# Query and key rows cut into 16 and 2, and the rows of negated maxima sent from ScalarE's queue, in a two-layer transformer kernel

## The chip, the cores and the metric

The kernel runs on one core of one Trainium2 chip. The metric is the device time of one execution in microseconds (us). TensorE (PE) multiplies, VectorE (DVE), ScalarE (ACT) and GpSimd (POOL) do the rest, SyncE (SP) only issues DMAs.

## What is computed

Two transformer blocks, one after the other, on `x` of 8 batches x 256 tokens x 288 channels, with 16 heads of 18 values (`DH = 18`). In the first ("layer 0") the 16 heads of a token attend to each other (`nthk`, with k over heads); the second ("layer 1") is ordinary attention over tokens, with q and k normalized per head:

```
# layer 0                                            # layer 1
qkv = modulate(layernorm(x)) @ W + b                 qkv = modulate(rmsnorm(x)) @ W.T + b
attn = einsum('nthd,ntkd->nthk', q*scale, k)         q, k = rmsnorm(q), rmsnorm(k);  q = q*DH**-0.5
attn = softmax(attn)                                 attn = softmax(einsum('bhqd,bhkd->bhqk', q, k))
out = einsum('nthk,ntkd->nthd', attn, v)             o = einsum('bhqk,bhkd->bhqd', attn, v)
x = x + gate * (out reordered @ W2 + b2)             x = x + gate * (o @ W2 + b2)
x = x + gate * mlp(modulate(layernorm(x)))           x = x + gate * mlp(modulate(rmsnorm(x)))
```

In both layers the kernel subtracts the maximum of the scores before the exponential.

## The kernel before

Work goes batch by batch through a pipeline of steps. In a step, each engine works on up to five batches at once (class `Stages`): `n` is normalized, `a` has its q and k made, `b` its maxima, `c` its scores, exponentials and products with v, `t` its projection. The order within a step is written out by hand on each engine, in 16 slots (`s` in `range(SLOTS)`); all engines wait on semaphores for each other, and each works strictly in its own order. After the attention steps of a layer come its MLP steps.

**The stack.** Scores need more precision than one pass of TensorE in fp32r gives, so q and k are each divided into a high and a low part (`qk_hi`, `qk_lo`), and the products hi*hi, hi*lo and lo*hi are made in one matmul by stacking the parts along the contraction: `stack` (a view of `big`) holds for each parity of a batch and each side (0 is q, 1 is k) three groups of 18 partitions, one for each part, for 16 heads x 256 tokens. Rows 54 to 61 hold masks (loaded once, line 464: 8 partitions to 8 partitions), and row `KSUM` = 96 on q's side holds the negated maxima, so that a matmul over 97 rows gives scores less their maxima.

**How it is filled** (batch `a`). TensorE transposes q and k rows in three units (`heads_transpose`, line 1184): units 0 and 1 hold 7 + 7 heads of q and of k as 126 partitions x 512 columns, unit 2 the last two heads. ScalarE scales them into `qk_y` (line 666), VectorE rounds them to `qk_hi` (line 950), GpSimd subtracts to `qk_lo` (line 525). SP then moves them: `stack_rows` (line 342) issues three DMAs for each side, each from 126 partitions (18 values x 7 heads) of 2 KB to 18 partitions, and `stack_tail` (line 358) six for the last two heads, each of 36 pieces of 1 KB to 18 partitions. All twelve count on one semaphore, `stack_in`. Side 0 may be overwritten only when the scores of batch `c`, of the same parity, have been read: the wait on `st_ps`, after 16 heads in layer 0 and 14 in layer 1 (the tail then waits for 16).

**Who waits for it.** TensorE's first maxima product of a batch: `max_scores_tok` (line 1216, matmul line 1225) at slot 2 of the next step in layer 0, `max_scores` (line 1206, matmul line 1212) at slot 4 in layer 1. VectorE reduces the maxima, ScalarE negates them (lines 687, 693), and SP moves the result into row 96 in two halves of 8 KB: `max_row_tok` (line 392) in layer 0, `max_row` (line 374) in layer 1. TensorE's score products (lines 1236 and 1267) wait for these rows on `maxrow_in`. In layer 0 the two issues stand in SP's order between the six large transfers and the six tails; in layer 1 the two halves stand ahead of the stack of that step.

In layer 1 q and k are first normalized: ScalarE squares the rows, VectorE sums them per head (`head_sums`, line 911) and makes the reciprocal root in a chain of 12 short instructions (`rsqrt_heads`, line 925), and GpSimd multiplies (`qk_norm`, line 510). In layer 0, v goes through DRAM in another order: `v_to_dram` and `v_to_groups` (lines 379, 384), behind the tails on SP.

Of the kernel before, what the change touches and what calls it, by code (L numbers as in the profile page):

```python
# [6 lines left out]
F32 = mybir.dt.float32  # L7
# [7 lines left out]
P = 128  # L15
NB = 8
FREE = 2
TOK = 256
# [8 lines left out]
BH = 7  # L27
BLK = BH * DH
TAILH = H - 2 * BH
TAIL = BLK - TAILH * DH  # L30
# [6 lines left out]
STACK_DMAS = 12  # L37
# [104 lines left out]
def build(nc, A, out):  # L142
    with ExitStack() as ctx:  # L143
# [10 lines left out]
        qk_gain = sb("qk_gain", [P, 2, 2])  # L154
# [75 lines left out]
        of_unit = lambda bank, m: ps[:, bank, :].rearrange("p (a c r) -> p a c r", a=2, r=2)[:, :, :, m - window(m)]  # L230
        v_rows = sq[:, :].rearrange("p (t d) -> p t d", t=NT)
# [75 lines left out]
        def _(sp):  # L307
# [34 lines left out]
            def stack_rows(B, side, free):  # L342
# [15 lines left out]
            def stack_tail(B, free):  # L358

                made = B.n * 3 + 3  # L360
                wait(sp, st_ps, free)
                sp.wait_ge(qkhi_done, made)
                hi = qk_hi[TAIL:BLK, 2, :, :].bitcast(F32)
                lo = qk_lo[TAIL:BLK, 2, :, :].bitcast(F32)
                to = lambda r, side: stack[DH * r:DH * r + DH, B.par, side, 2 * BH:H, :].bitcast(F32)
# [26 lines left out]
            def max_row_tok(B):  # L392

                sp.wait_ge(negmax_done, B.n * 2 + 2)
                for half in range(2):
                    sp.dma_start(stack[KSUM:KSUM + 1, B.par, 0, 8 * half:8 * half + 8, :].bitcast(F32),
                                 negmax_tok[64 * half:64 * half + 64, :].bitcast(F32)).then_inc(maxrow_in[half], 16)

            def attention(layer):
                def step(k, i):  # L400
                    st = Stages(layer, k, i)

                    if layer == 1 and st.has_c:
                        max_row(st.c, 1)
                    if st.has_c:
                        load_gate(st.c, 0)
                    if layer == 1 and st.has_b:
                        max_row(st.b, 0)
# [7 lines left out]
                    if layer == 0 and st.has_b:  # L416
                        max_row_tok(st.b)
                    if st.has_a:
                        stack_tail(st.a, st.c.n * H + H if st.has_c else 0)
# [63 lines left out]
        def _(pool):  # L483
# [26 lines left out]
            def qk_norm(B, t):  # L510

                m = B.n - NB
                pool.wait_ge(rs_chain, (m + 1) * 12)
                for side in range(2):
                    row = qk_row[:, t, side * D:side * D + 2 * BLK].rearrange("p (b d h) -> p b d h", b=2, d=DH)
                    r = rs[:, t, side * H:side * H + 2 * BH].rearrange("p (b h) -> p b h", b=2)
                    for b in range(2):
                        pool.tensor_tensor(row[:, b, :, :], row[:, b, :, :],
                                           r[:, b, :].unsqueeze(1).to_broadcast([P, DH, BH]), ALU.mult)
                    row = qk_row[:, t, side * D + 2 * BLK:(side + 1) * D].rearrange("p (d h) -> p d h", d=DH)  # L520
                    r = rs[:, t, side * H + 2 * BH:(side + 1) * H]
                    last = pool.tensor_tensor(row, row, r.unsqueeze(1).to_broadcast([P, DH, TAILH]), ALU.mult)
                last.then_inc(norm_done, 1)

            def qk_low(B, unit):
                rows = BLK
                pool.wait_ge(qkhi_done, B.n * 3 + (unit + 1))
                pool.tensor_tensor(qk_lo[0:rows, unit, :, :], qk_y[0:rows, unit, :, :],  # L528
                                   qk_hi[0:rows, unit, :, :].bitcast(F32), ALU.subtract).then_inc(qklo_done, 1)
# [98 lines left out]
        def _(act):  # L628
# [23 lines left out]
            def qk_out(B, t, side):  # L652
                act.wait_ge(qk_ps, B.n * 4 + (2 * t + side + 1))
                if t == 0 and side == 0:
                    wait(act, qkt_ps, B.n * 3)
                bank = BANK_A[side]
                act.activation(qk_row[:, t, side * D:(side + 1) * D], ps[:, bank, 0:D], ACT.Copy
                               ).then_inc(row_done, 1)
# [882 lines left out]
```

## Time and profile before

| | |
|---|---|
| median of 3 runs | 1052.61 us (1051.66 to 1054.73) |
| profiled execution, its own time | 1051.26 us |
| its span, first to last instruction | 1049.5 us |
| mean granted TensorE clock | 0.886 of full speed |
| TensorE busy, matmuls / weight loads | 817.5 us (78%) / 711.9 us (68%) |
| VectorE, ScalarE, GpSimd busy | 514.5, 387.2, 397.1 us |
| DMA packets | 67740, 61.00 MB |

Layer 0's attention runs from about 50 to 385 us of the span, layer 1's from about 565 to 885, each followed by its MLP. A busy share says little in such a pipeline: what matters is on what TensorE waits, and since when that has been under way. The views used below are the list of waits (who waited for whom), the timeline (instructions in order of time, neighbours of one form merged), and windows (busy time of each engine in a stretch, with TensorE's granted clock, the busy share of the 16 DMA engines, and what they moved).

### The profile page before, as it was taken

How to read it: one execution, taken by the hardware profiler on the slowest of the kernel's cores; microseconds unless marked ns; L12 is line 12 of the kernel's file. 1: busy time of each engine (PE TensorE's matmuls, PEld its weight loads, DVE VectorE, ACT ScalarE, POOL GpSimd, SP SyncE). 2: the span in 40 equal slices, each digit the busy share in tenths (PEclk: the TensorE clock that was granted, in tenths of full speed). 3: DMA queues.
4: the chain of work that ended last, by engine and by line, in shares of the span. 5: the costliest groups of instructions: out<-in, count | busy, mean ns of one | idle time of the engine just before them, and what ended most of it. 6: DMA issues, size and time to landing. Idle time of an engine off the chain costs nothing. (4 is left out here: it accounts for less than half of the span.)

```text
span 1049.5 us, 15414 instructions
## 1 busy us (share of the span) xinstructions
PE 817.5 (78%) x5592; PEld 711.9 (68%) x5592; DVE 514.5 (49%) x1167; ACT 387.2 (37%) x901; POOL 397.1 (38%) x479
## 2 busy tenths in 40 slices
PE   2686797887977967799983567877977686789997
PEld 0346686776876847799982445666856564689997
DVE  3354524524423435455656456666765453445552
ACT  2122533423423354223422236445654455222321
POOL 8122313313212114555556215534542311355653
PEclk9798988988988988899995579889988897699999
DMA  7535225225134150000200232123213303000002
GB/s 244 183 69 97 62 37 97 50 48 97 37 61 89 21 141 12 7 7 12 85 2 22 45 75 63 31 57 74 49 27 74 75 2 136 6 7 7 12 7 96
DMA packets 67740, 61.00 MB, mean 58 GB/s; under 512 B 37864, under 2 KB 52712, under 8 KB 67408
## 3 DMA queue, kind: packets, MB, share of 16 engines
q1 hardware_dynamic: 67664, 60.01, 24.1%
q8 instruction: 45, 0.74, 0.3%
q14 instruction: 31, 0.25, 0.1%
HBM read 26.14 MB, written 4.76 MB: 29 GB/s over the span
## 5 line engine op out<-in xcount | busy, mean ns | idle before, releaser
L1412 PE MATMUL ps<-hs,big 128*128 128x256 f32 (+1 forms) x1008 | 130.5, 288 | 7.8 <-POOL hs L507 6.4
L1412 PEld LDWEIGHTS ps<-hs,big 128*128 128x128 f32 (+1 forms) x1008 | 127.0, 197 | 9.1 <-issue 8.0
L965 DVE TENSOR_REDUCE mx<-ps 128x2 f32<-128x512 f32 x128 | 85.7, 687 | 88.6 <-PE ps L1212 88.3
L711 ACT ACTIVATE prob<-ps 128x512 f32<-128x512 f32 x128 | 76.2, 597 | 130.2 <-PE ps L1267 130.1
L1166 PE MATMUL ps<-wqkv,hs 128*128 128x288 f32 (+1 forms) x672 | 114.6, 329 | 9.8 <-DVE hs L902 3.3
L533 POOL TENSOR_TENSOR o_lo<-o_y,o_hi 128x256 fp32r<-128x256 f32 x64 | 48.0, 750 | 196.0 <-DVE o_hi L984 196.0
L1236 PE MATMUL ps<-big 97*128 97x256 f32 x256 | 81.5, 456 | 50.4 <-DMA big<-negmax_tok 50.1
L1425 PE MATMUL ps<-big,g_hi 128*128 128x288 f32 x576 | 119.1, 301 | 1.8 <-issue 1.8
L1166 PEld LDWEIGHTS ps<-wqkv,hs 128*128 128x128 f32 (+1 forms) x672 | 107.2, 217 | 15.0 <-ACT y L647 5.8
L780 ACT ACTIVATE g_y<-ps 128x256 f32<-128x256 f32 x144 | 54.9, 384 | 166.6 <-PE ps L1412 159.6
L703 ACT ACTIVATE prob<-ps 128x256 f32<-128x256 f32 x128 | 49.0, 384 | 160.2 <-PE ps L1236 154.9
L569 POOL TENSOR_TENSOR g_lo<-g_y,g_hi 128x768 fp32r<-128x768 f32 x48 | 88.9, 1854 | 38.6 <-DVE g_hi L1044 38.6
L1236 PEld LDWEIGHTS ps<-big 97*128 97x128 f32 x256 | 62.8, 307 | 58.2 <-DMA big<-negmax_tok 52.9
L1212 PE MATMUL ps<-big 96*128 96x256 f32 x256 | 61.5, 335 | 51.8 <-DMA big<-qk_lo 49.8
L973 DVE TENSOR_REDUCE mx_tok<-ps 128x2 f32<-128x256 f32 x128 | 54.4, 426 | 89.4 <-PE ps L1225 86.1
L1425 PEld LDWEIGHTS ps<-big,g_hi 128*128 128x128 f32 x576 | 94.0, 193 | 2.2 <-issue 2.2
L528 POOL TENSOR_TENSOR qk_lo<-qk_y,qk_hi 126x512 fp32r<-126x512 f32 x48 | 61.5, 1282 | 86.8 <-DVE qk_hi L959 86.8
L1425 PE MATMUL ps<-big,g_lo 128*128 128x288 f32 x288 | 85.9, 298 | 0.0
L1212 PEld LDWEIGHTS ps<-big 96*128 96x128 f32 x256 | 47.0, 230 | 56.4 <-DMA big<-qk_lo 51.5
L647 ACT ACTIVATE y<-ps,mod 128x256 f32<-128x256 f32 (+1 forms) x96 | 46.9, 560 | 82.1 <-PE ps L1154 82.1
L1225 PE MATMUL ps<-big 96*128 96x256 f32 x256 | 76.1, 435 | 0.9 <-DMA big<-qk_lo 0.6
L539 POOL TENSOR_TENSOR x_sb<-x_sb,res 128x288 f32<-128x288 f32 x32 | 26.1, 814 | 114.8 <-DVE res L993 114.8
(109 smaller groups left out, 1487.9 us busy)
## 6 DMA issues: line engine op xcount, KB each, us to landing
big<-qk_hi SPq DMA_DIRECT2D x64, 252.0 KB
big<-qk_lo SPq DMA_DIRECT2D x32, 252.0 KB
ada_w<-in_ada_w SPq DMA_DIRECT2D x2, 2976.0 KB, 10.4
gate<-gates_scratch SPq DMA_DIRECT2D x32, 144.0 KB, 3.3
stage<-in_w SPq DMA_DIRECT2D x6, 576.0 KB, 7.5
stage<-in_wqkv SPq DMA_DIRECT2D x6, 432.0 KB, 6.8
stage<-in_w SPq DMA_DIRECT2D x6, 432.0 KB, 4.3
x_sb<-in_x SPq DMA_DIRECT2D x4, 576.0 KB, 8.3
```

The lines of the kernel that those rows point to most:

```text
L528: pool.tensor_tensor(qk_lo[0:rows, unit, :, :], qk_y[0:rows, unit, :, :], qk_hi[0:rows, unit, :, :].bitcast(F32), ALU.subtract).then_inc(q ...
L569: pool.tensor_tensor(g_lo[:, B.par, 3 * j:3 * j + 3, :], g_y[:, par, :, :], g_hi[:, B.par, 3 * j:3 * j + 3, :].bitcast(F32), ALU.subtract) ...
L711: act.activation(prob[:, h % (2 * GH), :, :].rearrange("p a t -> p (a t)"), ps[:, BANK_ST[h % 2], :], ACT.Exp).then_inc(exp_done, 1)
L780: act.activation(g_y[:, (B.par + j) % 2, m % 3, :], ps[:, BANK_F1[m % 3], 0:TOK], func).then_inc(gelu_done, 1)
L965: dve.tensor_reduce(mx[:, :, h], ps[:, BANK_MAX[h % 2], :].rearrange("p (a t) -> p a t", a=NT), AX.X, ALU.max).then_inc(max_done, 1)
L973: dve.tensor_reduce(mx_tok[:, m::SLOTS], of_unit(BANK_MAX[m % 2], m), AX.X, ALU.max).then_inc(max_done, 1)
L1166: ins = pe.matmul(ps[:, bank, 0:D], hs[0:rows, B.par, a, tok], w[0:rows, b, cols], start=(n == 0), stop=(n == len(passes) - 1))
L1212: ins = pe.matmul(ps[:, BANK_MAX[h % 2], t * TOK:(t + 1) * TOK], q[:, t * P:(t + 1) * P], k, start=True, stop=True)
L1225: ins = pe.matmul(ps[:, BANK_MAX[m % 2], half * TOK:(half + 1) * TOK].rearrange("p (c r) -> p c r", r=2), by_group(KSUM, B.par, 0, g), by_ ...
L1236: ins = pe.matmul(ps[:, BANK_ST[m % 2], half * TOK:(half + 1) * TOK].rearrange("p (c r) -> p c r", r=2), by_group(KSUM + 1, B.par, 1, g), ...
L1412: ins = pe.matmul(ps[:, BANK_F1[m % 3], 0:TOK], w1[0:rows, b, cols], hs[0:rows, B.par, a, :], start=(n == 0), stop=(n == len(passes) - 1))
L1425: ins = pe.matmul(ps[:, BANK_F2[t], 0:D], g[:, B.par, m, tok], w2[:, w, m, :], start=(n == 0), stop=(n == 3 * NM - 1))
```

## The change

The 18 values of a head are divided into 16 and 2. Units 0 and 1 now hold the first 16 values of all 16 heads of q and of k, as 128 partitions x 512 columns (16 values x 8 heads, two halves); unit 2 holds the last 2 values of q and of k in 64 partitions x 256 columns. The column order of the weights becomes two blocks of 8 heads, and ScalarE's copy of q or k out of PSUM becomes two instructions, so that the first 16 values of everything stand together in `qk_row` and the rest behind them.

In the stack, the three parts now occupy partitions 0 to 47 in groups of 16, and 48 to 53 in groups of 2. SP issues six transfers from 128 partitions to 16 partitions, and then, in place of the six tails, twelve transfers from 16 partitions (1 KB each) to one partition. A side's first transfer waits in both layers for 16 heads of batch `c`. The rows of negated maxima are issued by ScalarE, right behind the instruction that made them.

VectorE sums the squares of 16 values in one instruction and adds the squares of the other two in a second one, whose result a thirteenth link of the chain takes in.

```diff
-BH = 7
-BLK = BH * DH
-TAILH = H - 2 * BH
-TAIL = BLK - TAILH * DH
+BH = H // 2
+DM = 16
+DR = DH - DM
+REST = 4 * P
...
-STACK_DMAS = 12
+STACK_DMAS = 6 + 6 * DR
...
-                hi = qk_hi[0:BLK, side, :, :].rearrange("p a t -> p (a t)").bitcast(F32)
-                lo = qk_lo[0:BLK, side, :, :].rearrange("p a t -> p (a t)").bitcast(F32)
+                hi = qk_hi[:, side, :, :].rearrange("p a t -> p (a t)").bitcast(F32)
+                lo = qk_lo[:, side, :, :].rearrange("p a t -> p (a t)").bitcast(F32)
...
-                    to = stack[DH * r:DH * r + DH, B.par, side, 0:2 * BH, :].rearrange("d (h a) t -> d h (a t)", a=2)
+                    to = stack[DM * r:DM * r + DM, B.par, side, :, :].rearrange("d (h a) t -> d h (a t)", a=2)
...
+            def stack_rest(B):
...
-                sp.dma_start(to(0, 0), hi[:, 0, :]).then_inc(stack_in[B.par], 16)
-                sp.dma_start(to(0, 1), hi[:, 1, :]).then_inc(stack_in[B.par], 16)
-                sp.dma_start(to(1, 0), hi[:, 0, :]).then_inc(stack_in[B.par], 16)
-                sp.dma_start(to(2, 1), hi[:, 1, :]).then_inc(stack_in[B.par], 16)
-                sp.wait_ge(qklo_done, made)
-                sp.dma_start(to(2, 0), lo[:, 0, :]).then_inc(stack_in[B.par], 16)
-                sp.dma_start(to(1, 1), lo[:, 1, :]).then_inc(stack_in[B.par], 16)
-
-            def max_row(B, half):
-                sp.wait_ge(negmax_done, B.n * 2 + (half + 1))
-                sp.dma_start(stack[KSUM:KSUM + 1, B.par, 0, 8 * half:8 * half + 8, :].bitcast(F32),
-                             negmax[:, half, :].bitcast(F32)).then_inc(maxrow_in[half], 16)
+                for part in (qk_hi, qk_lo):
+                    if part is qk_lo:
+                        sp.wait_ge(qklo_done, made)
+                    for side in range(2):
+                        for r in range(3):
+                            if (r == (2 if side == 0 else 1)) == (part is qk_lo):
+                                for e in range(DR):
+                                    row = 3 * DM + DR * r + e
+                                    sp.dma_start(stack[row:row + 1, B.par, side, :, :].bitcast(F32),
+                                                 part[REM * side + H * e:REM * side + H * e + H, 2, 0, :].bitcast(F32)
+                                                 ).then_inc(stack_in[B.par], 16)
...
-                        full = H if layer == 0 else 2 * BH
-                        stack_rows(st.a, 0, st.c.n * H + full if st.has_c else 0)
+                        stack_rows(st.a, 0, st.c.n * H + H if st.has_c else 0)
...
+                made = ps[:, bank, 0:D].rearrange("p (b x) -> p b x", b=2)
+                act.activation(qk_row[:, t, 2 * P * side:2 * P * (side + 1)].rearrange("p (b x) -> p b x", b=2),
+                               made[:, :, 0:P], ACT.Copy)
+                act.activation(qk_row[:, t, REST + REM * side:REST + REM * (side + 1)].rearrange(
+                    "p (d h b) -> p b d h", d=DR, b=2), made[:, :, P:].rearrange("p b (d h) -> p b d h", d=DR),
+                    ACT.Copy).then_inc(row_done, 1)
...
+            def max_row(B, half):
+
+                act.wait_ge(negmax_done, B.n * 2 + (half + 1))
+                src = negmax_tok[64 * half:64 * half + 64, :] if B.layer == 0 else negmax[:, half, :]
+                act.dma_start(stack[KSUM:KSUM + 1, B.par, 0, 8 * half:8 * half + 8, :].bitcast(F32), src.bitcast(F32)
+                              ).then_inc(maxrow_in[half], 16)
...
                             negate_max_tok(st.b)
+                            max_row(st.b, 0)
...
+                            max_row(st.b, 1)
                         if layer == 1 and st.has_c and s == 4:
                             negate_max(st.c, 1)
+                            max_row(st.c, 1)
                         if layer == 1 and st.has_b and s == 12:
                             negate_max(st.b, 0)
+                            max_row(st.b, 0)
...
+                dve.tensor_reduce(ss[:, t, :].rearrange("p (c h) -> p c h", c=4),
+                                  sq[:, 0:REST].rearrange("p (c d h) -> p c h d", c=4, d=DM), AX.X, ALU.add)
+                rest = sq[:, REST:REST + 2 * REM].rearrange("p (s d h b) -> p d s h b", s=2, d=DR, b=2)
+                last = dve.tensor_tensor(ss_rem[:, t, :].rearrange("p (s b h) -> p s h b", s=2, b=2),
+                                         rest[:, 0], rest[:, 1], ALU.add)
...
+                rows = P if unit < 2 else 2 * REM
+                for half in range(2 if unit < 2 else 1):
+                    lo = 2 * P * unit + half * P if unit < 2 else REST
```

SP's queue in a full step of layer 0, before: the second side of the stack, the two halves of the row, the tails (L366 to L372), v.

```order
L356 DMA big<-qk_hi 18x7x512 [waits qkhi_done]
L356 DMA big<-qk_hi 18x7x512
L356 DMA big<-qk_lo 18x7x512 [waits qklo_done]
L396 DMA big<-negmax_tok 1x64x32 [waits negmax_done]
L396 DMA big<-negmax_tok 1x64x32
L366 DMA big<-qk_hi 18x2x256 [waits qkhi_done,st_ps]
L367 DMA big<-qk_hi 18x2x256
L368 DMA big<-qk_hi 18x2x256
L369 DMA big<-qk_hi 18x2x256
L371 DMA big<-qk_lo 18x2x256 [waits qklo_done]
L372 DMA big<-qk_lo 18x2x256
L381 DMA v_scratch<-sq 128x2x288 [waits v_done]
```

The same place now:

```order
L359 DMA big<-qk_hi 16x8x512 [waits qkhi_done]
L359 DMA big<-qk_hi 16x8x512
L359 DMA big<-qk_lo 16x8x512 [waits qklo_done]
L373 DMA big<-qk_hi 1x16x256 [waits qkhi_done]
L373 DMA big<-qk_hi 1x16x256 x7
L373 DMA big<-qk_lo 1x16x256 [waits qklo_done]
L373 DMA big<-qk_lo 1x16x256 x3
L379 DMA v_scratch<-sq 128x2x288 [waits v_done]
```

The wait for `negmax_done` is gone from SP, twelve short transfers stand where six tails stood, and v's transfer is behind them.

SP's queue at the start of a layer-1 step, before: the second half of the row of `c`, the gate, the first half of the row of `b`, then the stack of `a`.

```order
L376 DMA big<-negmax 1x8x256 [waits negmax_done]
L338 DMA gate<-gates_scratch 128x288 [waits f2g_done]
L376 DMA big<-negmax 1x8x256 [waits negmax_done]
L356 DMA big<-qk_hi 18x7x512 [waits qkhi_done,st_ps]
L356 DMA big<-qk_hi 18x7x512
L356 DMA big<-qk_lo 18x7x512 [waits qklo_done]
```

The same place now:

```order
L341 DMA gate<-gates_scratch 128x288 [waits f2g_done]
L359 DMA big<-qk_hi 16x8x512 [waits qkhi_done,st_ps]
L359 DMA big<-qk_hi 16x8x512
L359 DMA big<-qk_lo 16x8x512 [waits qklo_done]
```

Neither half of the row is ahead of the stack any more; the wait for `st_ps` stays, and its value is now that of 16 heads.

ScalarE in a full step of layer 0 now (before, the two DMAs were not there, and these rows were otherwise the same):

```order
L711 ACTIVATE lnsum<-ps 128x256 [waits recip_done,sum_ps]
L714 ACTIVATE recip<-lnsum 128x256 [waits oy_done,ln_done]
L678 ACTIVATE negmax_tok<-mx_tok 128x32 [waits maxrow_in0,maxrow_in1,max_done]
L684 DMA big<-negmax_tok 1x64x32 [waits negmax_done] x2
L711 ACTIVATE lnsum<-ps 128x256 [waits recip_done,sum_ps]
L714 ACTIVATE recip<-lnsum 128x256 [waits oy_done,ln_done]
```

The two issues stand between the negation and the next group's logarithm.

## Rows read from the trace of the kernel before

**Rows 1.** Waits, whole span: waiter, releaser, us in total, times, longest.
```profile
PE ps L1236 <- DMA big<-negmax_tok: 50.1, 8, 7.4
PE ps L1212 <- DMA big<-qk_lo: 49.8, 8, 8.8
```

**Rows 2.** Timeline of SP's queue, a layer-0 step: start, us, line, tiles, count.
```profile
158.07 1.65 SPq L356 DMA_DIRECT2D big<-qk_hi  x2
...
165.08 1.15 SPq L396 DMA_DIRECT2D big<-negmax_tok  x2
...
170.47 0.75 SPq L372 DMA_DIRECT2D big<-qk_lo  x1
```

**Rows 3.** Timeline of TensorE, layer 0: start, us, line, form, count, idle before.
```profile
140.99 1.22 PE L1225 MATMUL ps<-big 96*128 96x256 f32 x4
...
173.22 1.32 PE L1236 MATMUL ps<-big 97*128 97x256 f32 x4 [6.86 <-DMA big<-negmax_tok]
...
181.74 1.22 PE L1225 MATMUL ps<-big 96*128 96x256 f32 x4
```

**Rows 4.** Windows: busy by engine, then granted clock, DMA share, GB/s.
```profile
20.00:24.00 4.00, 4.00 (x6) 0.37 (x4) 3.41 (x4) 1.17 (x1) 2.16 (x1) 1.00 0.44 52
...
37.00:43.00 6.00, 1.51 (x6) 1.10 (x6) 2.90 (x11) 0.61 (x2) 0.90 (x2) 0.58 1.01 433
...
165.00:169.00 4.00, 1.36 (x10) 0.96 (x8) 3.90 (x8) 0.85 (x3) 1.99 (x2) 1.00 0.61 121
```

**Rows 5.** Timeline, the last layer-0 step.
```profile
363.71 1.17 SPq L396 DMA_DIRECT2D big<-negmax_tok  x2
...
366.23 1.24 PE L1236 MATMUL ps<-big 97*128 97x256 f32 x4 [1.24 <-DMA big<-negmax_tok]
```

**Rows 6.** Issues of lines 396 and 356: duration ns min/median/max.
```profile
L396 SPq DMA_DIRECT2D big<-negmax_tok x16: 516/592/727, 86.8 to 364.3; - x16
...
L356 SPq DMA_DIRECT2D big<-qk_hi x64: 758/786/1480, 55.0 to 824.5; - x64
```

**Rows 7.** Timeline of SP's queue and of TensorE, layer 1.
```profile
676.70 0.65 SPq L376 DMA_DIRECT2D big<-negmax  x1
677.45 1.64 SPq L356 DMA_DIRECT2D big<-qk_hi  x2
...
679.90 0.40 PE L1267 MATMUL ps<-big 97*128 97x256 f32 x2
...
694.03 1.22 PE L1212 MATMUL ps<-big 96*128 96x256 f32 x4 [4.99 <-DMA big<-qk_lo]
...
821.17 1.64 SPq L356 DMA_DIRECT2D big<-qk_hi  x2
...
837.34 1.22 PE L1212 MATMUL ps<-big 96*128 96x256 f32 x4 [7.50 <-DMA big<-qk_lo]
```

**Rows 8.** Timeline of SP's queue and of VectorE, second step of layer 1.
```profile
604.23 1.61 SPq L356 DMA_DIRECT2D big<-qk_hi  x2
...
602.28 0.42 DVE L959 CAST qk_hi<-qk_y 126x512 fp32r<-126x512 f32 x1
```

**Rows 9.** Timeline of SP's queue and of TensorE, start of layer 0.
```profile
54.97 1.71 SPq L356 DMA_DIRECT2D big<-qk_hi  x2
...
71.97 1.35 PE L1225 MATMUL ps<-big 96*128 96x256 f32 x4 [0.64 <-DMA big<-qk_lo]
...
80.78 1.62 SPq L356 DMA_DIRECT2D big<-qk_hi  x2
...
102.32 1.18 PE L1225 MATMUL ps<-big 96*128 96x256 f32 x4
```

**Rows 10.** Windows after two waits of TensorE in layer 1.
```profile
694.00:702.00 8.00, 7.57 (x40) 5.26 (x40) 5.87 (x18) 2.38 (x6) 0.73 (x1) 0.62 0.07 11
621.70:629.00 7.30, 7.26 (x39) 5.36 (x40) 4.51 (x13) 1.70 (x4) 0.00 (x0) 0.54 0.00 0
```

**Rows 11.** Groups of instructions, ScalarE: ScalarE's copy of q or k.
```profile
L657 ACT ACTIVATE qk_row<-ps 128x288 f32<-128x288 f32 x64 | 23.5, 411 | 17.7 <-PE ps L1166 12.4 <-POOL x_sb L575 5.2
```

More of the change, by code:

```diff
@@ L230, in build @@
         of_unit = lambda bank, m: ps[:, bank, :].rearrange("p (a c r) -> p a c r", a=2, r=2)[:, :, :, m - window(m)]
+        of_side = lambda tile, unit: (tile[:, unit, :, :].rearrange("p a t -> p (a t)") if unit < 2
+                                      else tile[0:2 * REM, 2, 0, :])
         v_rows = sq[:, :].rearrange("p (t d) -> p t d", t=NT)
@@ L390, in v_to_groups @@
                              v_dram[B.par].rearrange("(j g) (h d) -> h j g d", j=TG, h=H)).then_inc(v_in[B.par], 16)
[L392 to L397, printed above, removed]
             def attention(layer):
@@ L512, in qk_norm @@
                 m = B.n - NB
-                pool.wait_ge(rs_chain, (m + 1) * 12)
+                pool.wait_ge(rs_chain, (m + 1) * 13)
                 for side in range(2):
-                    row = qk_row[:, t, side * D:side * D + 2 * BLK].rearrange("p (b d h) -> p b d h", b=2, d=DH)
-                    r = rs[:, t, side * H:side * H + 2 * BH].rearrange("p (b h) -> p b h", b=2)
+                    row = qk_row[:, t, 2 * P * side:2 * P * (side + 1)].rearrange("p (b d h) -> p b d h", b=2, d=DM)
+                    r = rs[:, t, side * H:(side + 1) * H].rearrange("p (b h) -> p b h", b=2)
                     for b in range(2):
                         pool.tensor_tensor(row[:, b, :, :], row[:, b, :, :],
[L519 to L522, printed above, removed]
+                                           r[:, b, :].unsqueeze(1).to_broadcast([P, DM, H // 2]), ALU.mult)
+                    row = qk_row[:, t, REST + side * REM:REST + (side + 1) * REM].rearrange("p (d h b) -> p d h b", d=DR, b=2)
+                    last = pool.tensor_tensor(row, row, r.rearrange("p b h -> p h b").unsqueeze(1)
+                                              .to_broadcast([P, DR, H // 2, 2]), ALU.mult)
                 last.then_inc(norm_done, 1)
             def qk_low(B, unit):
-                rows = BLK
                 pool.wait_ge(qkhi_done, B.n * 3 + (unit + 1))
-                pool.tensor_tensor(qk_lo[0:rows, unit, :, :], qk_y[0:rows, unit, :, :],
-                                   qk_hi[0:rows, unit, :, :].bitcast(F32), ALU.subtract).then_inc(qklo_done, 1)
+                pool.tensor_tensor(of_side(qk_lo, unit), of_side(qk_y, unit), of_side(qk_hi, unit).bitcast(F32),
+                                   ALU.subtract).then_inc(qklo_done, 1)
             def o_low(B, g):
@@ L915, in head_sums @@
                     wait(dve, norm_done, m * NT)
-                for side in range(2):
-                    dve.tensor_reduce(ss[:, t, side * H:side * H + 2 * BH].rearrange("p (b h) -> p b h", b=2),
-                                      sq[:, side * D:side * D + 2 * BLK].rearrange("p (b d h) -> p b h d", b=2, d=DH),
-                                      AX.X, ALU.add)
-                    last = dve.tensor_reduce(ss[:, t, side * H + 2 * BH:(side + 1) * H],
-                                             sq[:, side * D + 2 * BLK:(side + 1) * D].rearrange("p (d h) -> p h d", d=DH),
-                                             AX.X, ALU.add)
+                dve.tensor_reduce(ss[:, t, :].rearrange("p (c h) -> p c h", c=4),
[3 more added lines that the diff above has]
+                                         rest[:, 0], rest[:, 1], ALU.add)
                 last.then_inc(ss_done, 1)
@@ L935, in link @@
                         head_max(*between.pop(0))
-                    dve.wait_ge(rs_chain, m * 12 + chain[0])
+                    dve.wait_ge(rs_chain, m * 13 + chain[0])
+                link(dve.tensor_tensor(ss[:, :, :], ss[:, :, :], ss_rem[:, :, :], ALU.add))
                 link(dve.tensor_scalar(ss[:, :, :], ss[:, :, :], EPS1 * EPS1, None, ALU.max))
@@ L950, in qk_high @@
             def qk_high(B, unit):
-                rows = BLK
                 dve.wait_ge(qky_done, B.n * 3 + (unit + 1))
@@ L958, in qk_high @@
                         dve.wait_ge(stack_in[other], stack_count(B, -1))
-                dve.tensor_copy(qk_hi[0:rows, unit, :, :], qk_y[0:rows, unit, :, :]).then_inc(qkhi_done, 1)
+                dve.tensor_copy(of_side(qk_hi, unit), of_side(qk_y, unit)).then_inc(qkhi_done, 1)
             def head_max(B, h):
@@ L1099, in _ @@
             dve.tensor_copy(qk_gain[:, 1, 0:1], gains[:, 2:3])
+            dve.tensor_copy(qk_gain[0:REM, 1, 2:3], gains[0:REM, 2:3])
+            dve.tensor_scalar(qk_gain[REM:2 * REM, 1, 2:3], gains[REM:2 * REM, 3:4], float(DH) ** 0.5, None, ALU.mult)
             dve.tensor_scalar(qk_gain[:, 1, 1:2], gains[:, 3:4], float(DH) ** 0.5, None, ALU.mult).then_inc(gain_set, 1)
@@ L1195, in heads_transpose @@
                 bank = BANK_A[unit % 2]
-                for half in range(2):
-                    if unit < 2:
-                        lo, rows = unit * D + half * BLK, BLK
-                    else:
-                        lo, rows = (half + 1) * D - BLK, BLK
+                rows = P if unit < 2 else 2 * REM
+                for half in range(2 if unit < 2 else 1):
+                    lo = 2 * P * unit + half * P if unit < 2 else REST
                     for t in range(NT):
```

32 lines of the change are left out of this document (8 added, 24 removed).

## The prediction

> **What bounds the kernel now.** The sum is made against the profiled execution: 1051.26 us with a span of 1049.5, 1.35 us below the median of 1052.61; I add the change in span to 1051.3. A difference of 0.3% (3 us) is about what runs of this kernel can tell from none.
>
> I read the list of waits first. TensorE works in order, and DMAs end only two kinds of its idle time: eight waits for the row of negated maxima in layer 0, and eight for the stack in layer 1 [rows 1]. The timeline of a layer-0 step shows the first. SP issues the six large stack transfers from 158.07, the two 8 KB rows at 165.08, the six tails until 171.2 [rows 2]. TensorE stands still until 173.22, when the rows have landed, and reaches the batch's first maxima product at 181.74, with no wait for the stack there; one step before, that product started at 140.99 [rows 3]. So a period is 40.7 us: 17.1 from this product to the first stack issue, 23.7 from there to the next one. The stack has slack in it, the row has none.
>
> Why is the row late? In the last layer-0 step nothing stands ahead of it in SP's queue: issued at 363.71, TensorE goes on at 366.23, 2.5 us [rows 5]; in the full step 8.1 us. The 5.6 us between them are the stack's data ahead of it.
>
> In layer 1 the stack itself is waited for: from first issue to product 16.6 us (677.45 to 694.03) in one step and 16.2 (821.17 to 837.34) in the last [rows 7]; I take 16.3. Almost all of that is transfer. Six of 126 x 2 KB and six of 36 x 1 KB are 1.77 MB; the windows show 121 GB/s while they run, at a DMA share of 0.61, 9.8 of 16 engines [rows 4]: 14.6 us, plus 0.8 of issue [rows 6], which leaves 0.9 of latency.
>
> **What sets 121 GB/s** decides this change. The three windows of rows 4 differ in destination: 18 partitions here; 8 partitions (the masks, 20:24) with 52 GB/s on 7.0 busy engines; 128 partitions with 433 GB/s on 16. Per busy engine that is 12.3, 7.4 and 27 GB/s, so an engine's own limit isn't it. Per destination partition it is 6.7 and 6.5 where few are written: the narrow end sets the rate. The Trainium skill has such a rule ("SBUF — State Buffer", section "Door 1: The DMA port swizzle"): bandwidth goes by how many of 16 ports the partitions reach, partitions 0 to 15 reach four, and it lists 104 GB/s for them. It speaks against this change: by it a large transfer would take 2.52 us, and the sum below would be 4 us higher.
>
> **Large transfers** [rows 4, 6]. Six of 256 KB (262,144 B) to 16 partitions, at 6.7 GB/s for each, 107 GB/s: 2.45 us, 14.7 us for six; before, 258,048 B at 121 took 2.13, 12.8 for six. Bounds: engine-limited at 433 GB/s, 0.6 us each, where issuing (0.59) sets the pace; and the 52 GB/s of the masks, which I exclude since twice the partitions are written. I take 2.45, from the nearest row.
>
> **Row transfers.** The six tails (1.8 us) go; twelve transfers of 16 KB come, each into one partition. No row shows this. At one partition's share, 6.7 GB/s, each would take 2.4 us. But the second negmax row of rows 5 had 1.9 us from its issue to TensorE's start; less 0.59 of issue and 0.9 of latency, 8 KB took at most 0.4 us, so 16 KB at most 0.8. Below, issuing allows 0.59 [rows 6]. I take 0.61, the rate of four partitions, 27 GB/s: 7.3 us for twelve. The Trainium skill's table in the same section has 27.6 GB/s for partitions 0 to 3, which would be 0.59.
>
> **The stack in all.** 0.6 issue (taken as the first of rows 6, a transfer from 64 partitions to one, not as the second, 0.79), 0.9 latency, 14.7 and 7.3: 23.5 us from first issue to first product, against 16.3. That is 7.2 us more for each batch.
>
> **The extra wait in layer 1.** Side 0 may be issued after 16 heads of the batch before, not 14. Now SP issues at 677.45, held by the negmax wait ahead of it (676.70); the sixteenth head's scores run from 679.90 for 0.4 us [rows 7]. So 2.85 us later, in five batches; in batch 2, where no projection stands between, I reckon 1.3. Batch 1 gains: no scores are waited for, and SP no longer waits for negmax: it issued at 604.23, while qk_hi was ready at 602.70 [rows 8]: -1.5. Layer 1: 8 x 7.2 + 5 x 2.85 + 1.3 - 1.5 = 71.7 us.
>
> **Layer 0.** SP's six issues and twelve more (18 x 0.59 = 10.6) are hidden by 22 us of transfer. The row, on ScalarE's queue, passes the backlog: it lands 2.5 to 8.1 us after its issue, and the wait at 173.22 shrinks or goes. But then the stack is late: 17.1 + 23.5 = 40.6 against the period of 40.7. **The saved wait reappears at the maxima product, and the gain is nothing** for five batches. Batch 0 had no slack (issued 54.97, product 71.97 after a 0.64 us wait for the DMA [rows 9]): +7.2. Batch 1 had 21.5 us (80.78 to 102.32), and the last batch, whose step has as little work around it, is reckoned like it: +2 each. Layer 0: +11.
>
> **Clock.** After the 8.6 us wait TensorE ran at a mean grant of 0.54 for 7.3 us, after one of 5 us at 0.62 for 8 [rows 10]: both mostly the 1.2 GHz level. Lost time is 0.46 x 7.3 = 3.4 and 0.38 x 8 = 3.0. Layer 1's waits grow, so 0.4 x 8 = +3.
>
> **The rest, together.** ScalarE's copy of qk becomes two instructions, bounded by once more 0.41 us [rows 11], four per batch, 26 us on an engine idle for 60% of the span; its two DMA issues (0.6 each) stand ahead of exps and logarithms that have slack. One more link in the reciprocal chain (0.2 us), fewer transposes and a smaller third unit cost or give under 1 us in the two start-up steps where nothing covers them. v_scratch goes out behind the rows, some 8 us later; it has about that much cover, and nothing of it is in the sum.
>
> **Sum:** 1051.3 + 71.7 + 11 + 3 = 1137 us.
>
> **Rivals.**
> *The engines were the limit after all.* The slowest dimensions were 126 and 18, now 128 and 16. For: the share of 0.61 shows some nine engines at work before, and 16 could give more. The Trainium skill's page "DMA: Bandwidth & Descriptors" (section "Why a DMA increments its semaphore by 16 and not by 1") has the rule: as many engines, up to 16, as divide both slowest dimensions, 9 before and 16 after; the trace's share agrees with the 9. Against: 7.4 GB/s per engine in the masks' window. Then issuing sets the pace, 18 x 0.59 + 0.9 + 0.6 = 12.1 us for the stack, 4.2 less. Layer 1: -34 + 14 = -20; layer 0: 7 x 5.6 of row wait and 4 for batch 0, -43, and some 1.5 us of low clock each, -10: 978 us. It decides for a faster kernel where the stack takes under about 18.6 us: with x us more than now, 9x + 14 balances 7 x (7.3 - x) at x = 2.3.
> *The rows overlap* with each other or the end of the large transfers, costing half or less: stack 19.5 us, x = 3.2, 9 x 3.2 + 14 - 7 x 4.1 = +14: 1065 us. For: consecutive rows go to different partitions. Against: every one is behind the same queue's data.
> *The rows are slower*, 0.8 us each as rows 5 allow: 2.3 us more in 15 batches, +35: 1172 us.
>
> **How the numbers follow.** Forecast 0.60; rows overlap 0.13; engines 0.14; rows slower 0.10; things cancel to within 0.3%, 0.03. Faster 0.14, same 0.03, slower 0.83. The forecast's own range is 1115 to 1160 (2.45 by 5%, 0.59 to 0.7 per row); taking in the overlap case and most of the slower one, the range is 1055 to 1175.
>
> **What would show it.** Right: about 105 GB/s at a DMA share near 1.0 while the large transfers run, 23 to 24 us from first issue to maxima product in both layers, TensorE's waits for negmax_tok mostly gone and new ones at the maxima products of layer 0, waits of some 15 us in layer 1, a layer-0 period near 41 us and a layer-1 period near 46. Wrong: 150 GB/s or more in that window, a stack under 19 us, or a layer-0 period under 38.

## The result and the profile after

| | before | after |
|---|---|---|
| median of 4 runs each | 1053.13 us | 1157.39 us (1156.18 to 1161.42) |
| ratio, 95% interval | | 1.0996 [1.0965, 1.1028] |
| profiled execution, its span | 1049.5 us | 1155.8 us, itself 1157.61 |
| mean granted clock of TensorE | 0.886 | 0.851 |

The change makes the kernel 10% slower. The list of waits, to be read against rows 1 (waiter, releaser, us in total, times, longest):

```profile
PE ps L1204 <- DMA big<-qk_lo: 101.2, 8, 16.8
PE ps L1228 <- DMA big<-negmax_tok: 86.5, 8, 13.2
...
PE ps L1217 <- DMA big<-qk_lo: 5.1, 1, 5.1
PE ps L1259 <- DMA big<-negmax: 4.0, 1, 4.0
```

The wait for the stack in layer 1 has doubled, from 49.8 to 101.2 us, as forecast. But the wait for the row of maxima in layer 0, which was to shrink or go, has grown from 50.1 to 86.5. The timeline of a layer-0 step, of SP and ScalarE's queue, then of TensorE, beside rows 2 and 3:

```profile
179.47 1.25 SPq L359 DMA_DIRECT2D big<-qk_hi  x2
180.76 0.60 SPq L359 DMA_DIRECT2D big<-qk_lo  x1
181.41 1.25 SPq L359 DMA_DIRECT2D big<-qk_hi  x2
182.71 0.60 SPq L359 DMA_DIRECT2D big<-qk_lo  x1
183.35 5.34 SPq L373 DMA_DIRECT2D big<-qk_hi  x8
188.74 2.48 SPq L373 DMA_DIRECT2D big<-qk_lo  x4
191.26 0.58 SPq L379 DMA_DIRECT2D v_scratch<-sq  x1
```

```profile
186.38 0.23 ACT L678 ACTIVATE negmax_tok<-mx_tok 128x32 fp32r<-128x32 f32 x1
186.64 1.12 ACTq L684 DMA_DIRECT2D big<-negmax_tok  x2
```

```profile
200.06 1.33 PE L1228 MATMUL ps<-big 97*128 97x256 f32 x4 [12.25 <-DMA big<-negmax_tok]
...
209.25 1.10 PE L1217 MATMUL ps<-big 96*128 96x256 f32 x4
```

ScalarE issues the two halves of the row at 186.64, at once, while SP is in the middle of its twelve short transfers. They land between 198.5 and 200.0 (the trace's semaphore events), behind the six large transfers, whose landings are 2.3 us apart from 183.7 to 195.2, and in the middle of the short ones, which land until 201. TensorE has then stood still for 12.25 us, where rows 3 have 6.86, and when it gets to the next maxima product at 209.25 the stack has long been there.

The packets say the same. The trace keeps ScalarE's DMAs as a queue of their own, apart from SP's. The row's packets on that queue, 128 bytes each, do not start before 193.80, 7.2 us after the issue, and the last packet of the large transfers, 2 KB each on SP's queue, has started at 193.38. From then on the row's packets and those of the short transfers start side by side.

Windows in which the large transfers run, against the third of rows 4 (granted clock, DMA share, GB/s are the last three columns), and a window behind a layer-1 wait, against rows 10:

```profile
182.00:194.00 12.00, 5.81 (x47) 4.78 (x45) 7.46 (x19) 4.14 (x11) 4.91 (x7) 0.94 1.10 115
704.00:716.00 12.00, 6.32 (x55) 5.21 (x53) 5.21 (x16) 7.23 (x21) 2.16 (x6) 0.95 1.09 114
```

```profile
767.70:775.70 8.00, 7.11 (x40) 4.81 (x40) 6.20 (x17) 2.81 (x7) 0.73 (x1) 0.68 0.00 1
```

All sixteen engines count as busy, and they move 114 to 115 GB/s. A layer-1 step, against rows 7:

```profile
746.03 1.24 SPq L359 DMA_DIRECT2D big<-qk_hi  x2
...
749.26 1.51 SPq L359 DMA_DIRECT2D big<-qk_lo  x1
...
755.88 2.49 SPq L373 DMA_DIRECT2D big<-qk_lo  x4
```

```profile
767.72 1.22 PE L1204 MATMUL ps<-big 96*128 96x256 f32 x4 [12.98 <-DMA big<-qk_lo]
```

**Where the 106 us of span are.** TensorE's first maxima product of the first batch comes 9.5 us later (81.51 for 71.97): 5.3 of it is the stack, 4.2 an earlier part, most of it a wait of TensorE for VectorE in the start-up, which the change doesn't touch (22.8 us for 19.2; SP's first stack issue came between 55.0 and 58.9 in versions with the geometry before, and between 55.7 and 59.2 in those with the new one). From there to the last batch's product, layer 0 takes 309.2 us for 270.8: +38.4. To layer 1's first product another 6.5, in which lies the first batch's stack. Layer 1, first to last product, 303.0 for 249.7: +53.3. After it the changed kernel takes 1.5 us less (210.7 for 212.2).

### The profile page after: what moved, and what is told of

Same layout as the page of the kernel before. It is cut to its first block and busy times, and to the rows that moved or that the text cites. A ratio compares the mean times of both kernels' runs of the same rounds, so it can differ in the third digit from the quotient of the medians.

```text
span 1155.8 us, 15462 instructions
## 1 busy us (share of the span) xinstructions
PE 820.5 (71%) x5560; PEld 713.3 (62%) x5560; DVE 516.1 (45%) x1147; ACT 386.0 (33%) x949; POOL 389.9 (34%) x479
## 5 line engine op out<-in xcount | busy, mean ns | idle before, releaser
L1228 PE MATMUL ps<-big 97*128 97x256 f32 x256 | 81.2, 455 | 86.8 <-DMA big<-negmax_tok 86.5
L1204 PE MATMUL ps<-big 96*128 96x256 f32 x256 | 61.5, 335 | 102.3 <-DMA big<-qk_lo 101.2
L1160 PE MATMUL ps<-wqkv,hs 128*128 128x288 f32 (+1 forms) x672 | 118.8, 338 | 9.6 <-ACT y L630 3.5
L1160 PEld LDWEIGHTS ps<-wqkv,hs 128*128 128x128 f32 (+1 forms) x672 | 111.5, 226 | 14.6 <-ACT y L630 6.2
L511 POOL TENSOR_TENSOR qk_lo<-qk_y,qk_hi 128x512 fp32r<-128x512 f32 (+1 forms) x48 | 52.6, 1098 | 97.7 <-DVE qk_hi L949 97.7
```

The source lines that it names most:

```text
L511: pool.tensor_tensor(of_side(qk_lo, unit), of_side(qk_y, unit), of_side(qk_hi, unit).bitcast(F32), ALU.subtract).then_inc(qklo_done, 1)
L1160: ins = pe.matmul(ps[:, bank, 0:D], hs[0:rows, B.par, a, tok], w[0:rows, b, cols], start=(n == 0), stop=(n == len(passes) - 1))
L1204: ins = pe.matmul(ps[:, BANK_MAX[h % 2], t * TOK:(t + 1) * TOK], q[:, t * P:(t + 1) * P], k, start=True, stop=True)
L1228: ins = pe.matmul(ps[:, BANK_ST[m % 2], half * TOK:(half + 1) * TOK].rearrange("p (c r) -> p c r", r=2), by_group(KSUM + 1, B.par, 1, g), ...
```

## The experiments

The time from the first stack issue to the maxima product is read in a layer-1 step in which TensorE waits for it, "stack" below. It is 16.6 us before [rows 7] and 21.7 in the changed kernel (746.03 to 767.72). "Before" is 1054.56 us in the runs of e1 to e4, 1053.49 for e5 to e7, 1053.27 for e8 to e10.

**e1_row_act: only the row's queue.** The kernel before, with the changed kernel's `max_row` on ScalarE.

```diff
-                    if layer == 0 and st.has_b:
-                        max_row_tok(st.b)
...
                             negate_max_tok(st.b)
+                            max_row(st.b, 0)
+                            max_row(st.b, 1)
```

> The kernel before, with only the rows of negated maxima sent from ScalarE's queue. Theory A (a transfer starts behind all that was issued before it, on whichever queue): in layer 0 the row gains nothing, TensorE's wait for negmax_tok stays at 50 us in total or grows by the tails now ahead of it, up to 1.8 us a batch, to 50 to 62 us; layer 1 gains what SP was held for negmax, at most 2 us a batch. Time 1040 to 1060 us. Theory B (ScalarE's queue passes SP's backlog, as the prediction had it): the wait for negmax_tok falls to about 20 us, 4.4 us less in seven batches, since here the stack has slack; with layer 1's gain 1010 to 1025 us.

1044.04 us, ratio 0.9899 [0.9856, 0.9942]. Its waits:

```profile
PE ps L1229 <- DMA big<-negmax_tok: 53.2, 8, 7.7
PE ps L1205 <- DMA big<-qk_lo: 26.4, 8, 8.5
```

Theory A holds. In layer 0 the row gains nothing from the other queue (53.2 us, 50.1 before), and layer 0, first to last product, is 5.2 us longer. Layer 1 is 17 us shorter. Its stacks take as long as before (16.5 us on the mean, 16.4 before) and are issued sooner, since SP no longer stands at the wait for negmax: its period, the mean of the last six, is 33.4 us, not 35.9. So this half of the change, alone, is worth 1%.

The semaphore events tell where the order lies. A row is moved in 16 parts. In the kernel before, 7 of the first half's landed at 166.8, 1.7 us after the issue, and the other 9 at 172.7, though all came from one issue on SP's queue. In e1 it is 7 at 173.2 and 9 from 179.1 on, issued at 171.36 on ScalarE's. The large transfers there keep nine engines busy (share 0.61, rows 4; each shows nine events when it lands, in the changed kernel sixteen). Parts on the other seven pass; parts on the nine wait behind what those engines have, **whichever queue it came from**. In the changed kernel the large transfers use all sixteen, and all 16 parts of the row land together, at 198.5 or later; the row's transfer is the same one, so the early seven were no property of it. The packets in e1 agree: of the row's 128 on ScalarE's queue, 56 start between 172.8 and 173.8 and 72 between 177.9 and 178.8. The per-engine order is inferred from these counts; the trace doesn't name the engine of a part, nor does it tell whether the engine itself keeps the order or what hands it its packets.

**e2_geometry: only the division into 16 and 2.** The changed kernel, rows back on SP.

```diff
+                    if layer == 0 and st.has_b:
+                        max_row(st.b, 0)
+                        max_row(st.b, 1)
...
                             negate_max_tok(st.b)
-                            max_row(st.b, 0)
-                            max_row(st.b, 1)
```

> The changed kernel with the rows of negated maxima back on SP, in the old places: the geometry alone. Theory A (one order over both queues): in layer 0 the row is issued as early as ScalarE makes it, ahead of the twelve transfers into one partition instead of behind six of them, lands some 3 us sooner, and TensorE's wait for negmax_tok falls from 86.5 us to about 60 to 65; layer 1 stays within 2 us a batch, since the wait for 16 heads hides the one for negmax. Time 1128 to 1140 us, faster than the changed kernel by about 2%. Theory B (the queue decides, and ScalarE's is only a slow one): TensorE's wait falls further, to 7 us a batch as before, 1110 to 1120 us. Theory C (neither queue nor order matters): 1155 us.

1149.73 us, ratio 1.0904 [1.0863, 1.0944]. The time is in none of the three ranges; it is nearest to C's 1155. The waits, of which one of 9.8 us is listed without a releaser, though it stands before the same product and is as long as the ones before and after it (9.7 and 9.8):

```profile
PE ps L1230 <- DMA big<-negmax_tok: 60.9, 7, 11.5
...
PE ps L1230 <- issue: 9.8, 1, 9.8
```

So TensorE's wait for the row is 70.7 us, 16 less than in the changed kernel, and not 60 to 65 as A had it; it has not fallen to B's 7 us a batch either. What A says of the order is borne out: on SP, issued at 183.13 ahead of the short transfers, the two halves landed between 191.9 and 193.6, right behind the last large one (191.2). In that step TensorE goes on 18.7 us after the first stack issue (174.98 to 193.71), in the changed kernel 20.6 (179.47 to 200.06).

Of the 16 us only 8 are gained: from first to last product layer 0 takes 300.9 us for 309.2. The rest shows as longer work at a lower clock. TensorE's busy time in these two stretches, for the same matmuls, is 230.6 us at a mean grant of 0.82 here and 222.4 us at 0.84 in the changed kernel (the changed kernel first). Why the clock is lower is open.

```profile
81.51:390.71 309.20, 222.42 (x1379) 201.33 (x1380) 109.44 (x267) 97.71 (x277) 61.80 (x72) 0.84 0.57 58
77.78:378.66 300.88, 230.55 (x1378) 208.59 (x1379) 109.38 (x267) 96.77 (x277) 61.64 (x72) 0.82 0.53 59
```

Layer 1 has a period of 44.3 us here and 44.4 in the changed kernel: behind the wait for 16 heads, SP's wait for negmax cost nothing any more. The geometry with its wait, then, is the loss, and the row's new place adds 8 us to it.

**e3_wait16: only the wait for 16 heads.**

```diff
-                        full = H if layer == 0 else 2 * BH
+                        full = H
```

> The kernel before, with one wait changed: in layer 1 the first side of the stack is issued after 16 heads of batch c, not 14. As predicted for the change: 2.85 us in five batches and 1.3 in one, 15.5 us in all, 1068 us, with the wait for qk_lo in layer 1 growing from 50 to 62 to 66 us. Rival: issuing later is made good, because the transfers then meet fewer others, and nothing is lost: 1053 us. The measured layer-1 period of the changed kernel (8.4 us over the one before, 5.3 of it in the stack) speaks for 3 us a batch in all seven, 1070 to 1074 us.

1068.88 us, ratio 1.0133 [1.0093, 1.0174]: +14.3, where the prediction's two terms make 15.5. The waits for qk_lo are 65.1 us. The rival is out, and so is the 3 us in all seven batches (1070 to 1074 us).

**e7_half_rest: the price of a short transfer.** The last value of each head stays at home.

```diff
-STACK_DMAS = 6 + 6 * DR
+STACK_DMAS = 6 + 6
...
-                                for e in range(DR):
+                                for e in range(1):
```

> The changed kernel with six of the twelve transfers into one partition left out: the last of the 18 values of each head is not sent, so scores lack it. This prices a row transfer. Theory A (each costs about 0.5 us of transfer, one after the other, as their landings in the changed kernel suggest): six less take 3 us from the stack, in layer 1 3 us from each of eight batches, in layer 0 the row of maxima, issued behind six of them, comes up to 1.5 to 3 us sooner; 1157 - 24 - 15 = 1118 us, between 1110 and 1128. Theory B (they overlap with the large transfers or with each other, and the last large one sets the end): 1150 to 1157 us. Theory C (0.8 us each, as the prediction's slower case had it): 1085 to 1100 us.

1116.48 us, ratio 1.0583 [1.0535, 1.0630], 41 us below the changed kernel; stack 18.6 us. Its waits:

```profile
PE ps L1204 <- DMA big<-qk_lo: 76.7, 8, 13.3
PE ps L1228 <- DMA big<-negmax_tok: 72.6, 8, 10.9
```

Six transfers less take 3.1 us from the stack: 0.5 us each, one after the other. A holds; overlap (B) and 0.8 us (C) don't.

**e4_spread18: where the rows lie.** The kernel before; value d of part r goes to partition 5d+r, the masks to 5j+3. Count, size and engines of the transfers stay.

```diff
+spread = lambda r, n: slice(r, r + STEP * (n - 1) + 1, STEP)
...
-                    to = stack[DH * r:DH * r + DH, B.par, side, 0:2 * BH, :].rearrange("d (h a) t -> d h (a t)", a=2)
+                    to = stack[spread(r, DH), B.par, side, 0:2 * BH, :].rearrange("d (h a) t -> d h (a t)", a=2)
```

> The kernel before, with each part's 18 rows of the stack put at every fifth partition (value d of part r at partition 5d+r, masks at 5j+3), so that each transfer writes 18 partitions that reach over 0 to 87 in place of 18 that stand side by side. Nothing else is changed. Theory A (where the destination lies sets the rate): the large transfers take 1.1 us or less each, with the DMA share still at 0.6 or below, the stack 9 to 11 us from first issue to product in place of 16.3, layer 1's waits for qk_lo fall by 5 us a batch or more, layer 0's for negmax_tok by 3 to 4.5: 960 to 1000 us. Theory B (each destination partition takes 6.7 GB/s, wherever it lies) and Theory C (the number of engines, nine here, sets the rate): 121 GB/s as before, 1053 us.

990.56 us, ratio 0.9399 [0.9365, 0.9433]. Windows and waits:

```profile
154.00:158.00 4.00, 4.00 (x33) 3.38 (x33) 2.91 (x7) 2.74 (x7) 2.32 (x3) 1.00 0.58 181
644.00:649.00 5.00, 4.66 (x40) 4.21 (x43) 4.36 (x13) 3.10 (x7) 2.06 (x3) 1.00 0.57 186
```

```profile
PE ps L1237 <- DMA big<-negmax_tok: 23.3, 8, 3.9
...
PE ps L1213 <- DMA big<-qk_lo: 19.8, 8, 5.3
```

Eighteen rows as before, moved by nine engines as before (share 0.57), now go at 181 to 186 GB/s instead of 121 to 130, and both waits fall by more than half. The stack takes 12.6 us, longer than A's 9 to 11. B and C are out: the rate is a matter of which partitions are written.

**e5_spread16: the same in the changed kernel.** `DM * r:DM * r + DM` becomes `spread(r, DM)`, the short ones write partitions 80 to 82 and 85 to 87, and the masks lie at 5j+3.

> The changed kernel with its stack rows put at every fifth partition, as in the spread version of the kernel before: the transfers of 128 to 16 partitions write partitions 5d+r, each of the twelve others one partition behind them. Theory A (two limits: where the destination lies, and the engines that a transfer uses, each engine at some 20 GB/s as in the spread version of the kernel before, 180 GB/s on nine): with 16 engines the large transfers take 0.8 to 1.2 us, six of them 5 to 7 us in place of 14; the twelve row transfers stay at 0.6 us each; stack 13.5 to 15.5 us from first issue to product in place of 21.5. Time 1045 to 1075 us: much faster than the changed kernel, and no better than the kernel before, for the twelve rows and the wait for 16 heads stay. Theory B (the spread only helped because more than 16 partitions were written, or is worth nothing with 16 engines): 110 GB/s as now, 1157 us. Theory C (port and engine limits go away and the row transfers overlap too): stack 11 to 12 us, 1020 to 1035 us.

1020.83 us, ratio 0.9695 [0.9655, 0.9734]: below the range of A, and 137 us below the changed kernel.

```profile
648.00:652.00 4.00, 4.00 (x40) 3.28 (x40) 2.61 (x9) 2.72 (x8) 2.16 (x6) 1.00 1.05 221
```

```profile
PE ps L1205 <- DMA big<-qk_lo: 41.3, 8, 7.4
...
PE ps L1229 <- DMA big<-negmax_tok: 19.6, 8, 3.5
```

Large transfers land 1.16 us apart, not 2.3; the stack takes 14.0 us, as A had it (13.5 to 15.5). The time is the one C named (1020 to 1035), but C's stack of 11 to 12 us is not there. A's time was too high because I had not given layer 0 its whole gain: the wait for the row falls from 86.5 to 19.6 us. Against e4 this version still loses 30 us, with the stack 1.4 us longer, the twelve short transfers in it, and the wait for 16 heads.

**e8_step3 and e9_step2: distance, or groups?** The changed kernel, with parts at every third and every second partition (in e9 the short transfers and the masks lie on odd partitions from 33 on).

```diff
-                    to = stack[DM * r:DM * r + DM, B.par, side, :, :].rearrange("d (h a) t -> d h (a t)", a=2)
+                    to = stack[r:r + 3 * (DM - 1) + 1:3, B.par, side, :, :].rearrange("d (h a) t -> d h (a t)", a=2)
```

```diff
+                    first = (0, 1, 32)[r]
+                    to = stack[first:first + 2 * (DM - 1) + 1:2, B.par, side, :, :].rearrange("d (h a) t -> d h (a t)", a=2)
```

> The changed kernel with the three parts of the stack interleaved, value d of part r at partition 3d+r (0 to 47), the rest as it was. A large transfer took 2.3 us to 16 partitions side by side and 1.16 us to every fifth partition. Theory A (it is the distance between them, or how far they reach): every third is nearly as good as every fifth or lies between, 1.2 to 1.6 us, and better than every second. Theory B (partitions share ways in, in groups, and the group that gets most of a transfer's rows sets its time): the time is that of the fullest group, and it does not fall evenly with the distance. The Trainium skill ("SBUF — State Buffer", section "Door 1: The DMA port swizzle") lists the groups: four neighbours and the four that lie 32 above share a port. By that list, the fullest port gets 4 rows of 16 side by side, 3 of 16 at every third partition, and 2 at every second or fifth. With the two measured times as the ends (4 rows 2.3 us, 2 rows 1.16 us, 0.58 us a row), every third takes 1.7 us, the stack 18 us, and the time 1085 to 1105 us (from 1157 at 2.3 us and 1021 at 1.16 us, 119 us for each us). Theory A in the same way: 1025 to 1075 us.

> The changed kernel with the parts of the stack at every second partition: part 0 at 0, 2, .., 30, part 1 at 1, 3, .., 31, part 2 at 32, 34, .., 62, the short transfers and the masks on odd partitions from 33 on. Theory A (distance or reach): closer together than every third, so slower than that: 1.6 to 2 us for a large transfer, 1075 to 1120 us. Theory B (the fullest group sets the time, as listed in the Trainium skill's "SBUF — State Buffer", section "Door 1: The DMA port swizzle"): two rows in the fullest, as at every fifth: 1.16 us, 1018 to 1030 us, and faster than every third by some 70 us.

Every third: 1120.99 us, ratio 1.0633 [1.0602, 1.0665]. Every second: 1039.44 us, 0.9859 [0.9833, 0.9884]. Windows of both, a row each:

```profile
723.00:731.00 8.00, 6.19 (x54) 5.07 (x53) 4.97 (x15) 5.71 (x18) 2.17 (x6) 1.00 1.08 136
```

```profile
667.00:672.00 5.00, 5.00 (x48) 4.28 (x47) 3.62 (x13) 3.34 (x10) 2.16 (x6) 1.00 1.07 222
```

The wider spacing is the slower one by 8%, so neither distance nor reach sets the rate; A is out. B has the order right, and both times came out above its ranges, by 16 and 9 us (landings 1.98 and 1.28 us apart, where I had 1.7 and 1.16).

**e10_mix: a version better than both kernels.** e4 with the rows of layer 1 on ScalarE's queue; **e6_spread18_act** has them there in both layers.

> The kernel before with the spread stack and, besides, the rows of negated maxima from ScalarE's queue: the two parts that each made it faster, together. If their gains add: SP is not held by negmax in layer 1, 1.5 to 2.5 us a batch there, 10 to 15 us below the spread version alone, 975 to 982 us; TensorE's wait for the stack in layer 1 falls from 20 us to 5 or 10. Rival: with the stack at 12.6 us TensorE's own work is the period of layer 1 and an earlier issue gives nothing: 988 to 992 us.

> The kernel before with the spread stack, the rows of maxima on SP in layer 0, where they stand ahead of the tails, and on ScalarE's queue in layer 1, where they held SP: the better half of each of the two spread versions. From their maxima products: layer 0 takes 244.7 us from the first to the last with the rows on SP and 249.2 with them on ScalarE, layer 1 218.0 and 210.0. If both halves hold together, 978 to 983 us, 0.3 to 0.7% below the better of the two. Rival: layer 1 gains only what layer 0 lost, 985 to 990 us.

e6: 985.23 us, 0.9352 [0.9317, 0.9387], less than expected of it: its rows of layer 0 stand behind the tails again (25.4 us of waits). e10: 984.06 us, 0.9334 [0.9312, 0.9356], by the medians 6.5 us below e4, and not to be told from e6. Its layer 0 takes 244.7 us from first to last product and layer 1 210.5, as put together; the time is between the two expectations.

## Why the prediction was right, and where it was wrong

**The total was near, by errors that in part cancel, which is luck.** Forecast 1137 in a range of 1055 to 1175, measured 1157.39. By parts: layer 1 with the clock 75 us forecast, some 58 found (6.5 + 53.3 - 1.5); layer 0, 11 forecast, 48 found (9.5 + 38.4), of which 4 are not the change's. So layer 1 came out 17 us under its forecast and layer 0 some 33 over.

**The large transfers** were right in kind. "The narrow end sets the rate" stands: 107 GB/s forecast, 114 to 115 measured, with all sixteen engines held busy by it. But the measure I took for the narrow end was wrong, a rate for each destination partition. Rows side by side get 6.7 to 7.2 GB/s each; in e4 eighteen rows get 10, and the same sixteen rows get 136, 222 or 221 GB/s in all at every third, second or fifth partition. So partitions come in groups that share a way in, and groups of neighbours fill first.

The Trainium skill ("SBUF — State Buffer", section "Door 1: The DMA port swizzle") says which: four neighbours and the four that lie 32 above. Counted by that list, the rows in the fullest group, times their bytes, over the time of a transfer, give nearly one rate everywhere. Sixteen side by side, four rows of 16 KB at 114 GB/s in all: 28.5 GB/s. Every third, three rows at 136: 25.5. Every second, two at 222: 27.8. Every fifth, two at 221: 27.6. The kernel before, four rows of 14 KB at 121 [rows 4]: 27. The masks, four of their eight rows at 52 [rows 4]: 26. (By the landings, 1.98, 1.28 and 1.16 us apart, the three spread versions give 24.8, 25.6 and 28.2.) The four that lie 32 above are needed in this: by neighbours alone, the fullest group at every third partition would have two rows, as at every second, and the two differ by a factor of 1.6. The Trainium skill's table in that section has 27.6 GB/s for partitions 0 to 3, one port, and the trace agrees within some 10%. It does not agree with the rule of the Trainium skill, in the same section, that bandwidth goes by how many ports are reached: every third and every second partition both reach eight by its list. The fullest port decides.

**The stack** was the term mis-sized: +5.3 us a batch (21.7 on the mean of layer 1's eight steps, against 16.4), not +7.2. A large transfer took 2.3 us, not 2.45 (0.9 of the difference), and a short one 0.5, not 0.61 (e7), the rest. Eight times 1.9 us is 15 us, nearly all by which layer 1 stayed under its forecast.

**The wait for 16 heads** was right: 15.5 forecast, 14.3 in e3, and layer 1's period grew by 8.4 us (44.35 for 35.94), 5.3 of it the stack. Seven times 5.3 and the 14.3 make 51 of the 53.3 us between layer 1's first and last product.

**The row on ScalarE's queue** was the step that failed: "The row, on ScalarE's queue, passes the backlog". It doesn't. It waits on the DMA engines, not in SP's queue, as e1, the 7 and 9 parts and the packets show, and so layer 0 pays for the large transfers (14 us, not 13) and for five or so of the short ones besides: 12.25 us of wait where there were 6.86. The 36 us by which these waits grew are nearly all of the 38.4 that layer 0 lost between its first and last product. The step behind it fell too: as the row came late, the stack was never waited for in layer 0 but for batch 0, and "the saved wait reappears" had nothing to apply to. Rows 2 would have told: the row was issued at 165.08, ahead of the tails, and still landed only as the large ones ended. I put that down to its queue, and could not have told the two apart by those rows. That it had landed 2.5 us after its issue with nothing under way [rows 5] fits both.

**The clock** was right in size and not in place. TensorE's busy time over the whole span went from 817.5 to 820.5 us, the 3 us forecast (with 32 matmuls fewer). But between first and last product it grew in layer 0, from 220.5 to 222.4 us, and not in layer 1, 190.3 in both, where I had put it, although the grant after the wait at 767.7 was 0.68 for 8 us, mostly the 1.2 GHz level, as in rows 10. What the clock costs by itself was not tried.

**The rest**: ScalarE's second copy and the thirteenth link show in no wait of TensorE. v_scratch landed 10.1 us after its issue (3.4 before), the medians of the profile, and TensorE never waited for v.

**The rivals.** Engines as the limit: out where the rows stand side by side; with two rows in the fullest group, nine engines move 186 GB/s (e4) and sixteen 221 (e5), so there they begin to count. Overlap and slower rows: both out by e7.

## What to carry to other kernels

A transfer into few partitions was timed here by its fullest group of partitions, not by their number: before dividing work in another way, place the same rows at another stride, and count the fullest group first, for every third partition gained little. In the kernel before that was half a dozen lines and gave 6%; in the changed one it turned a loss of 10% into a gain of 3%.

Another queue was no way past a backlog when the transfers ahead occupied the same DMA engines: look at whether the parts of a small transfer land together. What it did give is a free issuing engine, 17 us of layer 1 in e1.

A shorter wait is not a shorter time: in e2 the wait for the row fell by 16 us and layer 0 by 8, and TensorE worked 8 us longer at a lower clock.

A forecast that rests on two terms of opposite error looks right in its sum; check each against a milestone.

## What was not expected of the hardware

- One transfer's 16 parts landed in two groups, 7 within 1.7 us and 9 after 7.6 us, on one queue.
- Partitions at every third ran at 136 GB/s, at every second at 222.
- A stack transfer took SP 0.60 us to issue in the changed kernel (the median; 0.79 before, rows 6), from 128 partitions in place of 126, and 0.59 for a short one:

```profile
L359 SPq DMA_DIRECT2D big<-qk_hi x64: 547/600/652, 59.2 to 925.1; - x64
```

```profile
L373 SPq DMA_DIRECT2D big<-qk_hi x128: 503/589/2026, 63.9 to 931.6; - x128
```

The kernel before has its shorter times in the same pattern: the tails, from 36 partitions to 18, took 0.75 us [rows 2] like the large ones, the row of maxima, from 64 to one, 0.59 [rows 6]. Why is open.
